# Attention stage: the statistics of the last norms in other steps, GpSimd's low parts behind the masked picture, one normed input in halves

### What does this kernel compute?

```python
def _gn(v, G=32, eps=1e-05):                  # groups of 2 channels x 32 x 32
    g = v.reshape(B_, G, C_ // G, H_, W_)
    m = jnp.mean(g, axis=(2, 3, 4), keepdims=True)
    s = jnp.var(g, axis=(2, 3, 4), keepdims=True)
    return ((g - m) / jnp.sqrt(s + eps)).reshape(v.shape)

def _L2_conv_ref(x, w1, b1, a1, w2, b2, a2, wa, ba, aa):
    e1 = _conv1x1(x, w1, b1, a1).reshape(N, -1, HW)       # 32 channels, PReLU
    e2 = _conv1x1(x, w2, b2, a2).reshape(N, -1, HW)
    asm = _conv1x1(x, wa, ba, aa).reshape(N, C, HW)
    score = jnp.einsum('nci,ncj->nij', e1, e2)            # 1024 x 1024 for each image
    score = jax.nn.softmax(score, axis=2)
    return jnp.einsum('nij,ncj->nci', score, asm).reshape(N, C, H, W)

x = x + _L0_conv_ref(_gn(x), ...)
x = x + _L1_conv_ref(_gn(x), ...)
x = x + _L2_conv_ref(_gn(x), ...)      # attention
x = x + _L3_conv_ref(_gn(x), ...)      # four shifted pictures, weighted, then 1x1
```

### What was edited?

The means of finished pairs (VectorE) move from before the maxima of step 15 to behind them, ahead of the last maximum's two parts; their squares (ScalarE) move from step 15 of pairs 2, 4, 6 to step 0 of pairs 3, 5, 7; the group matmuls of step 1 in pairs 3 and 5 go ahead of that step's products. In pairs 3, 4 and 5 GpSimd waits for the masked picture before its low parts instead of behind them. The normed input at the start of pair 1 is written in two halves, in steps 0 and 1, and the shifts that it needs are computed ahead of the two parts of pair 1's last maximum.

```diff
-            def attend(p, b, lead=True, lag=True, v0=9, extra={}, last={}):
+            def attend(p, b, lead=True, lag=True, v0=9, extra={}, last={}, end=None):
...
+                if end:
+                    end()
                 if lead:
                     both_parts(p + 1, 1)
...
+            def shifts_late():
+
+                v.wait_ge(s["root_done"], GN2B + 1 - GN1)
+                for q in range(3, PAIRS):
+                    i = v.tensor_scalar(SH[:, q:q + 1], GS[:, q, 0:1], SC[:, q:q + 1], -1.0, ALU.mult, ALU.mult)
+                i.then_inc(s["coef_ready"], 1)
...
-                                                12: lambda: coefs_var(GN2B, 3, PAIRS)})
-            v.wait_ge(s["root_done"], GN2B + 1 - GN1)
-            for q in range(3, PAIRS):
-                i = v.tensor_scalar(SH[:, q:q + 1], GS[:, q, 0:1], SC[:, q:q + 1], -1.0, ALU.mult, ALU.mult)
-            i.then_inc(s["coef_ready"], 1)
+                                                12: lambda: coefs_var(GN2B, 3, PAIRS), 15: shifts_late})
...
-            side = {2: {15: lambda: means(0, 2)},
-                    3: {2: lambda: coefs_var(GN3A, 0, 2), 6: lambda: masked(0)},
-                    4: {3: lambda: lerped(0), 6: lambda: masked(1), 15: lambda: means(2, 4)},
+            side = {3: {2: lambda: coefs_var(GN3A, 0, 2), 6: lambda: masked(0)},
+                    4: {3: lambda: lerped(0), 6: lambda: masked(1)},
                     5: {2: lambda: coefs_var(GN3B, 2, 4), 3: lambda: lerped(1), 6: lambda: masked(2)},
-                    6: {3: lambda: lerped(2), 6: lambda: masked(3), 15: lambda: means(4, 6)}}
+                    6: {3: lambda: lerped(2), 6: lambda: masked(3)}}
+            ends = {2: lambda: means(0, 2), 4: lambda: means(2, 4), 6: lambda: means(4, 6)}
             for p in range(1, PAIRS - 1):
-                attend(p, p % 3, extra=side.get(p, {}))
+                attend(p, p % 3, extra=side.get(p, {}), end=ends.get(p))
...
-            def normed_third():
+            def normed_third(h):
...
-                act(GB[0], X[:, 3, :], ACT.Identity, scale=SC[:, 3:4], bias=SH[:, 3:4]).then_inc(s["gb_third"], 1)
-
-            side = {1: {0: normed_third},
-                    2: {15: lambda: squares3(GN3A)},
-                    3: {3: lambda: masks(GN3A), 8: lambda: lerp(0)},
-                    4: {8: lambda: lerp(1), 15: lambda: squares3(GN3B)},
-                    5: {3: lambda: masks(GN3B), 8: lambda: lerp(2)},
-                    6: {8: lambda: lerp(3), 15: lambda: squares3(GN3C)}}
+                act(GB[0][:, h * HALF:(h + 1) * HALF], half(X, 3, h), ACT.Identity, scale=SC[:, 3:4],
+                    bias=SH[:, 3:4]).then_inc(s["gb_third"], 1)
+
+            side = {1: {0: lambda: normed_third(0), 1: lambda: normed_third(1)},
+                    3: {0: lambda: squares3(GN3A), 3: lambda: masks(GN3A), 8: lambda: lerp(0)},
+                    4: {8: lambda: lerp(1)},
+                    5: {0: lambda: squares3(GN3B), 3: lambda: masks(GN3B), 8: lambda: lerp(2)},
+                    6: {8: lambda: lerp(3)}}
...
-            attend(PAIRS - 1, 1, lead=False, extra={4: lambda: masks(GN3C), 15: lambda: masks(GN3D)})
+            attend(PAIRS - 1, 1, lead=False, extra={0: lambda: squares3(GN3C), 4: lambda: masks(GN3C), 15: lambda: masks(GN3D)})
...
                 if p < PAIRS - 2:
+                    if p > 2:
+                        g.wait_ge(s["masked_in"], p - 2)
                     low_z(p + 2)
...
-                    t.wait_ge(s["gb_third"], 1)
+                    t.wait_ge(s["gb_third"], 2)
...
+                    if n == 1 and p in (3, 5):
+                        t.wait_ge(s["m_copied"], 4 * p + 4)
+                        group3(GN3A if p == 3 else GN3B, 2 if p == 3 else 3)
                     if n >= 4:
                         products(p, b, n // 2 - 2, n % 2)
...
-                    if n == 1 and p in (3, 5):
-                        t.wait_ge(s["m_copied"], 4 * p + 4)
-                        group3(GN3A if p == 3 else GN3B, 2 if p == 3 else 3)
```

### What did one profiled run look like?

The page is one execution under the profiler, slowest core; times in us unless marked ns, Lnnn a source line. Parts: engine busy times, 40 slices in busy tenths (PEclk is TensorE's granted clock), DMA queues, the critical chain, the costliest instruction groups (busy, mean ns, idle before and its releaser), DMA issues.

```text
span 665.6 us, 8799 instructions
## 1 busy us (share of the span) xinstructions
PE 610.3 (92%) x2926; PEld 259.5 (39%) x2926; DVE 520.9 (78%) x840; ACT 387.0 (58%) x696; POOL 396.2 (60%) x251
## 2 busy tenths in 40 slices
PE   7888688888788999999999999999999999999987
PEld 5436233332245333233444434334443344432324
DVE  7996889999983347888868878698887988866662
ACT  3478289999854533306468485584755846657400
POOL 3464477878831214011995959759598495898710
PEclk9998799999989999999999999999999999999989
DMA  8800000000002548340403004040040400003663
GB/s 331 283 2 1 0 0 0 0 0 0 0 2 62 136 109 198 88 96 0 96 1 88 8 4 91 0 96 0 34 96 0 110 20 34 0 35 113 211 219 122
DMA packets 19798, 44.74 MB, mean 67 GB/s; under 512 B 5160, under 2 KB 5288, under 8 KB 19632
## 3 DMA queue, kind: packets, MB, share of 16 engines
q1 hardware_dynamic: 17040, 35.11, 18.2%
q10 hardware_dynamic: 1440, 4.55, 2.8%
q0 software_dynamic: 1280, 4.60, 2.4%
HBM read 10.42 MB, written 13.02 MB: 35 GB/s over the span
## 4 chain that ended last, share of the span: by engine, by line
PE 55%; DVE 27%; issue 8%; ACT 5%; POOL 3%; DMA 1%; DVEq 0%; POOLq 0%; ACTq 0%
PE PS L1806 14%; PE PS L1793 10%; PE PS L1771 7%; PE PS L1679 6%; DVE SM L766 5%; DVE RB L523 4%; PE PS L1760 3%; PE PS L1938 3%; PE PS L1688 2%; DVE RB L599 2%; DVE PS L591 2%; DVE RB L606 1%; DVE SM L502 1%; DVE RB L795 1%; PE PS L1558 1%
## 5 line engine op out<-in xcount | busy, mean ns | idle before, releaser
L766 DVE TENSOR_REDUCE SM<-PS 128x1 f32<-128x512 f32 x256 | 164.2, 683 | 46.8 <-PE PS L1771 46.3
L1203 ACT ACTIVATE RB<-PS 128x512 f32<-128x512 f32 x256 | 138.9, 595 | 88.3 <-PE PS L1793 86.0
L1452 POOL TENSOR_TENSOR RB<-RB 128x1024 f32<-128x1024 f32 x60 | 141.5, 2378 | 15.6 <-DVE RB L909 10.0
L1793 PE MATMUL PS<-R 98*128 98x512 f32 x256 | 96.1, 452 | 5.7 <-ACT RB L1203 5.6
L1771 PE MATMUL PS<-R 96*128 96x512 f32 x256 | 86.6, 411 | 4.5 <-DVE SM L766 3.9
L1806 PE MATMUL PS<-RB 128*64 128x512 f32 x320 | 85.6, 616 | 0.3 <-ACT RA L1219 0.2
L1793 PEld LDWEIGHTS PS<-R 98*128 98x128 f32 x256 | 39.4, 188 | 86.5 <-ACT RB L1203 52.2
L1602 PE MATMUL PS<-RA,W 128*128 (+1 forms) x128 | 63.0, 637 | 6.7 <-DVE RB L599 6.5
L1771 PEld LDWEIGHTS PS<-R 96*128 96x128 f32 x256 | 47.7, 189 | 33.2 <-DVE SM L766 20.6
L1452 POOL TENSOR_TENSOR EX<-EX,RB 128x1024 f32<-128x1024 f32 x24 | 56.4, 2370 | 2.1 <-issue 1.2
L1806 PE MATMUL PS<-RB,RA 128*64 128x512 f32 x192 | 51.8, 618 | 0.2 <-ACT RA L1219 0.2
(11 more groups left out here) (212 smaller groups left out, 1031.7 us busy)
## 6 DMA issues: line engine op xcount, KB each, us to landing
R<-WS SPq DMA_DIRECT2D x72, 128.0 KB, 2.4
planes<-R SPq DMA_DIRECT2D x8, 528.0 KB
X<-x SPq DMA_DIRECT2D x8, 512.0 KB, 8.4
RB<-RB SPq DMA_DIRECT2D x32, 128.0 KB, 4.1
RB<-RB ACTq DMA_DIRECT2D x14, 280.5 KB, 3.7
out<-X SPq DMA_DIRECT2D x7, 512.0 KB, 4.2
planes<-RA SPq DMA_DIRECT2D x6, 544.5 KB, 2.9
R<-R SPq DMA_DIRECT2D x20, 128.0 KB, 2.5
```

Source lines behind the costliest of these rows:

```text
L766: v.tensor_reduce(MX[:, par, tile, h:h + 1], bank(2 + h), AX.X, ALU.max)\
L1203: act(slot[:, h * HALF:(h + 1) * HALF], bank(4 + h), ACT.Exp).then_inc(s["p_ready"], 1)
L1452: i = g.tensor_tensor(out, out, PT[j % SLOTS][par], ALU.add)
L1793: mm(bank(4 + h), stack(b, par, 1)[0:98, j * P:(j + 1) * P], stack(b, par, 0)[0:98, h * HALF:(h + 1) * HALF]).then_inc(s["t_mm"], 1)
```

### How fast was the old version?

| what | value |
| --- | --- |
| time, median of 3 runs | 667.74 us |
| profiled execution: its own time, its span | 667.71 us, 665.6 us |
| busy over the span: TensorE, VectorE, GpSimd, ScalarE | 92%, 78%, 60%, 58% |
| first operand matmul (L1749) of step 2 to first value matmul (L1760), pairs 1 to 5 | 18.78, 18.75, 20.68, 20.04, 20.81 us |
| first value matmul (L1760) to the next pair's step 2 (L1749), pairs 1 to 4 | 21.39, 23.29, 21.36, 23.26 us |
| steps 7 and 8 of pair 6 (masked picture, no low parts) on the chain | no wait of TensorE over 0.3 us |
| ScalarE's L1203 waiting for TensorE's L1793, stretch 280 us on | 86.0 us |
| GpSimd additions (L1452): mean of one 128x1024 addition | 2.38 us |
| the two first additions of VectorE (L795) in pair 3 | 1.22 and 2.11 us |
| the masked picture (L909): beside GpSimd's low parts; in the last stretch (637.54 us) | 2.29; 1.28 us |

### Faster or slower?

Run time went down by 1.3%.

The changed kernel takes 658.58 us (median of 4 runs, 657.52 to 658.78) where the kernel before takes 668.26 us beside it (median of 4 runs, 667.01 to 669.13). The ratio is 0.9867, 95% interval 0.9848 to 0.9886. A second measurement, beside three of the experiments, gave 658.94 us and 0.9880 (0.9866 to 0.9895). Taken of 667.7 us the two ratios are 658.8 and 659.7 us, with the forecast of 659.2 us between them.

The account below looks back on a forecast made before the run. TensorE was taken to bound the attention stage, an ordinary step being 2.15 us of matmuls. Gains of 3.8, 4.2 and 0.5 us, with nothing returned, sum to 8.5 us: 659.2 us, range 657.0 to 663.0.

Parts of the forecast that it names:

- Ends of pairs 2, 4 and 6: Values to next operands: ScalarE's wait for the means delays TensorE's scores; about 1.25 us won three times, 3.8 us.
- Pairs 3, 4 and 5: Operands to values: GpSimd's low parts slow VectorE's second addition and masked picture; 4.2 of 5.3 us taken back.
- Pair 1: Its start: a normed input of 1.24 us costs TensorE 0.9 us; halves and earlier shifts give back about 0.5.
- That nothing would return: GpSimd's additions start some 3 us later but end about 3 us before the next pair's step 5: no loss.
- the way to slower: Late additions miss step 5 and run beside VectorE's lerp and first additions, pairs 4, 5, 6: 669 us; slower, chance 0.02.

### Why was the prediction right?

The forecast was 659.2 us by a gain of 8.5 us, from holds on TensorE in the attention stage that the change removes; the kernel took 658.58 us, ratio 0.9867 (0.9848 to 0.9886), and 0.9880 when measured again. The main cause: TensorE, the bound of the attention stage, no longer stalls behind two side jobs: the means that ScalarE waited for, and VectorE's additions and masked picture that GpSimd's low parts held up. The ends of pairs 2, 4 and 6 are 1.5 us shorter each, and the first halves of pairs 3, 4 and 5 are 1.4, 1.0 and 1.5 us shorter. One pair gives 1.1 us back.

- **Ends of pairs 2, 4 and 6: 3.8 us forecast, 4.5 traced.** The step was that ScalarE waits 2.60 us for the means ahead of the copies that TensorE needs, that of 1.93 us only the group matmuls' 0.45 stay, and that these would cost 0.2 us more by meeting the copies of the maxima in PSUM bank 7. The wait is now 0.53 us and harmless. The 0.2 us never came: with the group matmuls put back behind the products the ends are the same within 0.1 us and the ratio is 0.9868.
- **Pairs 3, 4 and 5: 4.2 us forecast, 4.0 traced.** The step was that VectorE's second addition and masked picture are held by GpSimd's low parts, and the maxima behind both. VectorE's addition fell from 2.11 to 1.21 us, the masked picture from 2.29 to 1.27. Making GpSimd wait for the masked picture, alone, gave these stretches in full (19.27, 19.01, 19.27 us) at 0.9951 of the kernel before.
- **Pair 1: 0.5 us forecast, 0.33 traced.** Writing the normed input in halves, with its shifts earlier, is too little for the time: alone 0.9994 (0.9986 to 1.0003).
- **That nothing would return was wrong, by 1.1 us.** The step was that GpSimd's additions, some 3 us later, still end before TensorE asks for them in step 5 of the next pair; the first to meet them was VectorE's lerp in step 3 (it blends a masked picture into its shifted copy). In pair 6 its instruction on 32 elements a partition took 1.57 us in place of 0.23, and the stretch 40.5 in place of 39.4 us. It was named as the way to slower, at 3 us in each of three pairs; in pairs 4 and 5 the same instruction took 1.26 us and TensorE hardly noticed.
- **Not in the forecast: 0.9 us in the last block.** Its last 128 matmuls of 1x1 products take 15.86 us before and 15.0 after, the granted clock 0.69 and 1.00 in three microseconds of them. All eight kept profiles of kernels with the whole change have 15.0 us, all six of kernels without some part of it 15.7 to 15.9. Why stays open.
- **The sum: 8.5 us forecast, 8.6 traced (7.77 in the attention stage and 0.86 in the last block), 8.0 to 8.9 by the ratios.** The first profiled executions differ by 10.1 us, but 1.45 of them lie ahead of the attention pairs, where a second execution of the changed kernel was as slow as the kernel before.
- **Not seen: the gains don't add.** Moving the means, squares and group matmuls alone gave 1.2 us (0.9982, 0.9963 to 1.0002), GpSimd's wait alone 3.3, both together 7.5 (0.9888, 0.9873 to 0.9903), which is what their traced waits come to. So the first falls short only when it is alone. Then a stall of 1.23 us in pair 5 stays, and behind it the granted clock was 0.67 over 4 us in the profile: four products took 1.75 us in place of 1.01, 1.5 us in all. Removing that one stall as well brought 0.9937 (0.9913 to 0.9961), where waits alone would give 0.9975. Shown is the fall in two profiles (the other behind pair 3's stall of 1.08 us); that it is the rest in the timed runs is inferred from their mean clocks, which account for a part only. Why stalls as long kept their clock in other profiles, that of the kernel before among them, stays open.

The mechanism was right, and the sum came out so close by luck, by errors that cancel: 0.7 us too little at the ends of the pairs and 0.9 in the last block against 1.1 us too much by the return, 0.2 in pair 1 and 0.2 in pairs 3 to 5.

The changed kernel isn't the best arrangement. With pair 6's lerp behind the maxima of step 3 and the last lerp waiting for GpSimd's additions it takes 656.44 us, ratio 0.9847 (0.9833 to 0.9860); in the profile pair 6 is 1.1 us shorter than in the changed kernel and the rest alike. The first of these two moves alone gives the 1.1 us back and loses 3.8 us behind it (662.38 us), because the last lerp then slips in between GpSimd's additions of pair 6; with the wait those 3.8 us are back.

### What carries over to other kernels?

In a stage where one engine is the bound, compare the same stretch of neighbouring iterations: what one iteration has more than its neighbour is the price of its side job, and the part of it that isn't the job's own work can be won (here 1.5 us at each end of a pair, 1.0 to 1.5 in each first half). When VectorE and GpSimd work in the same memory, look at who starts first, and let the one with room wait; delaying a GpSimd job moves everything behind it, so look for the first VectorE instruction that its new end meets, not only for the consumer of its result. Test parts together as well as alone: here a part that is worth 4.5 us beside the other gave 1.2 by itself.

### What did the runs show of the hardware?

- VectorE and GpSimd hold each other up for whole instructions in both directions: a VectorE instruction on 32 elements a partition took 1.26, 1.57 and 2.19 us beside GpSimd's 2.4 us additions and 0.23 without them; two GpSimd instructions took 2.51 us alone and 3.48 beside VectorE's masked picture.
- A stall of TensorE of 1.08 to 1.23 us, in a stage where it is otherwise over 90% busy, was followed in two profiles by a fall of the granted clock (0.90 and 0.67 over two stretches of 4 us, 0.78 and 0.79 in the other), worth 1.5 us each, more than the stall. In three other places stalls of 1.08 to 1.20 us left it at 1.00.
- The granted clock in a stretch that a change doesn't touch can still go with the change: 15.0 us in eight profiles for the last block's products, 15.7 to 15.9 in six.
- A wait added to VectorE made a kernel 5.9 us faster by the medians, 3.8 of it traced: GpSimd's last additions took 28.60 us in place of 29.55, and the gathers and additions behind them 2.5 us less.
